# A two-layer decoder on eight cores: first loads on two queues, score order of the first pair, copies ahead of gates, and an earlier split of the expert weights

## What was changed

The first loads go out on two queues: SyncE issues the pairs, the identity, the mask and the cross weights in a new order, and ScalarE issues the first layer's weights, their bias columns and the head rows. Identity, weights and columns get semaphores of their own. In step 0 the chain's scores of pair 0 come ahead of its values. GpSimd's memset of the cross keys waits for the normalisation of pair 1. In step 12 ScalarE takes the chain's pieces ahead of the experts', and in the first quarter of step 13 VectorE and TensorE do. The split of the expert weights runs from step 6, quarter 1, to step 7, quarter 0, and not in the four quarters of step 7.

```diff
-EARLY = 16 * 4
+EARLY = 16 * 2
...
     def prepare_scalar(self, act):
-        act.wait_ge(self.early_loaded, EARLY)
+        act.wait_ge(self.ident_loaded, 16)
...
+    def load_weights(self, eng):
         d = self.dram
+        eng.dma_start(self.w[:, :, :], d["w"]).then_inc(self.core.early_w_loaded if self.base == 0 else self.loaded, 16)
+        eng.dma_start(self.cols[:, :], d["cols"]).then_inc(self.core.early_loaded if self.base == 0 else self.loaded, 16)
...
     def transpose_xn(self, pe, p):
...
         if p == 0:
-            pe.wait_ge(self.core.early_loaded, EARLY)
+            pe.wait_ge(self.core.ident_loaded, 16)
...
             if back:
                 back.weigh_values(pe, back_pair, 2)
                 yield True
+            if early and t == 0:
+                front.multiply_scores(pe, front_pair, [0, 1])
+                yield True
             if front:
                 front.project_v(pe, front_pair)
                 yield True
...
         if r == 3:
-            if early:
+            if early and t > 0:
                 front.multiply_scores(pe, front_pair, [0, 1])
...
-    def setup_gpsimd(self, pool):
+    def setup_gpsimd(self, pool, last_xn):
+
+        pool.wait_ge(last_xn, 2)
         pool.memset(self.k_wide[:, :, :, :, :, :], 0.0).then_inc(self.zeroed, 1)
...
                     core.load_pair(sync, d["x"], 0)
-                    core.load_constants(sync, d["identity"], d["head_rows"])
-                    self0.load_weights(sync)
+                    core.load_identity(sync, d["identity"])
+                    core.load_pair(sync, d["x"], 1)
                     self0.load_mask(sync)
-                    core.load_pair(sync, d["x"], 1)
+                    cross0.load_raw(sync, 0)
+                    core.load_pair(sync, d["x"], 2)
                     self0.setup_sync(sync)
-                    for pair in range(2, PAIRS):
-                        core.load_pair(sync, d["x"], pair)
+                    core.load_pair(sync, d["x"], 3)
+                    cross0.load_raw(sync, 1)
                     cross0.setup_sync(sync)
...
-                    if step == 7:
-                        moe.split_gpsimd(pool, r)
+                    if (step, r) in ((6, 1), (6, 2), (6, 3), (7, 0)):
+                        moe.split_gpsimd(pool, (r + 3) % 4)
...
                     if (step, r) == (-1, 0):
+                        self0.load_weights(act)
+                        core.load_head_rows(act, d["head_rows"])
                         core.prepare_scalar(act)
...
-                    write_quarter([phase.scalar(act, t, r) for phase, t in active(step)])
-                    if step == 7:
-                        moe.split_scalar(act, r)
+                    parts = [phase.scalar(act, t, r) for phase, t in active(step)]
+                    write_quarter(parts[::-1] if step == 12 else parts)
+                    if (step, r) in ((6, 1), (6, 2), (6, 3), (7, 0)):
+                        moe.split_scalar(act, (r + 3) % 4)
...
-                    write_quarter([phase.vector(dve, t, r) for phase, t in active(step)])
+                    parts = [phase.vector(dve, t, r) for phase, t in active(step)]
+                    write_quarter(parts[::-1] if (step, r) == (13, 0) else parts)
...
-                    write_quarter([phase.tensor(pe, t, r) for phase, t in active(step)])
+                    parts = [phase.tensor(pe, t, r) for phase, t in active(step)]
+                    write_quarter(parts[::-1] if (step, r) == (13, 0) else parts)
```

More of the change, by code:

```diff
@@ L91, in __init__ @@
         self.x_loaded = [self.sem(f"x_loaded{p}") for p in range(PAIRS)]
-        self.early_loaded, self.consts_ready, self.filled = (
-            self.sem(what) for what in ("early_loaded", "consts_ready", "filled"))
+        self.ident_loaded, self.early_w_loaded, self.early_loaded, self.consts_ready, self.filled = (
+            self.sem(what) for what in ("ident_loaded", "early_w_loaded", "early_loaded", "consts_ready", "filled"))
         self.stats_ready, self.moments_ready, self.var_ready, self.rstd_ready = (
@@ L141, in normalise, with load_identity, load_head_rows @@
         return last
-    def load_constants(self, sync, identity, head_rows):
-        sync.dma_start(self.ident[:, :], identity).then_inc(self.early_loaded, 16)
-        sync.dma_start(self.head_rows[:, :], head_rows).then_inc(self.early_loaded, 16)
+    def load_identity(self, sync, identity):
+        sync.dma_start(self.ident[:, :], identity).then_inc(self.ident_loaded, 16)
+    def load_head_rows(self, act, head_rows):
+        act.dma_start(self.head_rows[:, :], head_rows).then_inc(self.early_loaded, 16)
     def load_pair(self, sync, x, pair):
@@ L241, in __init__ @@
             core.sem(f"{name}_{what}") for what in ("loaded", "prepared", "projected", "b_out_ready"))
-        self.weights_loaded = core.early_loaded if order == 0 else self.loaded
-        self.scaled = core.sem(f"{name}_scaled")
+        self.scaled, self.w_scaled = core.sem(f"{name}_scaled"), core.sem(f"{name}_w_scaled")
         if relative is not None:
@@ L260, in __init__ @@
         self.banks_probsT = psum[:, 6:8, :].rearrange("p b c -> p (b c)")
-    def load_weights(self, sync):
+    def load_weights(self, eng):
         d = self.dram
-        sync.dma_start(self.w[:, :, :], d["w"]).then_inc(self.weights_loaded, 16)
-        sync.dma_start(self.cols[:, :], d["cols"]).then_inc(self.weights_loaded, 16)
+        eng.dma_start(self.w[:, :, :], d["w"]).then_inc(self.core.early_w_loaded if self.base == 0 else self.loaded, 16)
+        eng.dma_start(self.cols[:, :], d["cols"]).then_inc(self.core.early_loaded if self.base == 0 else self.loaded, 16)
     def load_mask(self, sync):
@@ L305, in scale_weights @@
     def scale_weights(self, dve):
-        dve.wait_ge(self.weights_loaded, EARLY if self.base == 0 else 16 * self.loads)
-        dve.tensor_tensor(self.k_bias[:, :], self.core.head_rows[:, :], self.cols[:, 1:2].to_broadcast([C, QUADS]), ALU.mult)
-        last = dve.tensor_copy(self.bv_wide[:, :], self.cols[:, 2:3].to_broadcast([C, TOK]))
-        if self.scale_q != 1.0:
[L310 to L314, removed]
+        if self.base == 0:
+            dve.wait_ge(self.core.early_w_loaded, 16)
+        else:
+            dve.wait_ge(self.loaded, 16 * self.loads)
+        if self.scale_out != 1.0:
+            dve.tensor_scalar(self.w[:, 3, :], self.w[:, 3, :], self.scale_out, None, ALU.mult)
+        if self.scale_q != 1.0:
+            dve.tensor_scalar(self.w[:, 0, :], self.w[:, 0, :], self.scale_q, None, ALU.mult).then_inc(self.w_scaled, 1)
+        if self.base == 0:
+            dve.wait_ge(self.core.early_loaded, EARLY)
+        if self.scale_q != 1.0:
+            dve.tensor_scalar(self.cols[:, 0:1], self.cols[:, 0:1], self.scale_q, None, ALU.mult)
+        dve.tensor_copy(self.bv_wide[:, :], self.cols[:, 2:3].to_broadcast([C, TOK]))
+        dve.tensor_tensor(self.k_bias[:, :], self.core.head_rows[:, :], self.cols[:, 1:2].to_broadcast([C, QUADS]),
+                          ALU.mult).then_inc(self.scaled, 1)
     def setup_vector(self, dve):
@@ L382, in project_qk @@
         if p == 0:
-            pe.wait_ge(self.scaled, 1)
+            if self.scale_q != 1.0:
+                pe.wait_ge(self.w_scaled, 1)
+            else:
+                pe.wait_ge(self.scaled, 1)
         wait_for(pe, self.s.x_ready, n - 2)
@@ L905, in setup_sync @@
         d = self.dram
-        for which, source in enumerate((d["wq"], d["wv"])):
-            sync.dma_start(self.raw[:, which, :], source).then_inc(self.raw_loaded[which], 16)
         sync.dma_start(self.w_k[:, :], d["wk"]).then_inc(self.loaded, 16)
@@ L912, in setup_sync, with load_raw @@
         sync.dma_start(self.mask_raw[:, :], self.causal[:, 0:CTX]).then_inc(self.loaded, 16)
-    def setup_gpsimd(self, pool):
+    def load_raw(self, sync, which):
+        source = (self.dram["wq"], self.dram["wv"])[which]
+        sync.dma_start(self.raw[:, which, :], source).then_inc(self.raw_loaded[which], 16)
+    def setup_gpsimd(self, pool, last_xn):
+        pool.wait_ge(last_xn, 2)
         pool.memset(self.k_wide[:, :, :, :, :, :], 0.0).then_inc(self.zeroed, 1)
@@ L1270, in __init__ @@
         self.raw = [sb(what + "_raw", [C, E * F_TILES, 128], first=at - 2, last=at - 1) for what in ("gate", "up")]
-        self.w_hi = [sb(what + "_hi", [C, E * F_TILES, 128], F32R, at - 1, at + 4) for what in ("gate", "up")]
-        self.w_lo = [sb(what + "_lo", [C, E * F_TILES, 128], F32R, at - 1, at + 4) for what in ("gate", "up")]
+        self.w_hi = [sb(what + "_hi", [C, E * F_TILES, 128], F32R, at - 2, at + 4) for what in ("gate", "up")]
+        self.w_lo = [sb(what + "_lo", [C, E * F_TILES, 128], F32R, at - 2, at + 4) for what in ("gate", "up")]
         self.rank = sb("rank", [TOK, E], first=at - 1)
@@ L2198, in _ @@
                     if (step, r) == (0, 2):
-                        cross0.setup_gpsimd(pool)
```

(1 more changed line is left out.)

## What the kernel has to compute

```python
# x: (64, 128, 128), ctx_1024: (64, 77, 128), all float32
x = x + _L0_attn_ref(_layernorm(x), ...)     # causal, 16 heads of 8
x = x + _L0_xattn_ref(_layernorm(x), ctx_1024, ctx_1024, ...)   # causal, 16 heads of 64
x = x + _L0_ffn_ref(_layernorm(x), ...)      # 8 experts of 256, two chosen per token
x = x + _L1_attn_ref(_layernorm(x), ...)     # relative bias, 16 heads of 8
x = x + _L1_xattn_ref(_layernorm(x), ctx_1024, ctx_1024, mask_SxS2_bk1, ...)  # 16 heads of 8
x = x + _L1_ffn_ref(_layernorm(x), ...)      # gated columns, top 1 of 16
```

## Where the time went without the edit

| | us |
|---|---|
| median of 3 runs (430.72 to 431.01) | 430.85 |
| profiled execution, its own time | 429.37 |
| its span on the slowest core (cores 423.2 to 427.5) | 427.5 |
| TensorE matmul busy | 369.1 (86%) |
| VectorE busy | 319.6 (75%) |
| ScalarE busy | 225.4 (53%) |
| GpSimd busy | 197.7 (46%) |

### Profiler output for the unedited kernel

The page is one execution under the profiler, slowest core; times in us unless marked ns, Lnnn a source line. Parts: engine busy times, 40 slices in busy tenths (PEclk is TensorE's granted clock), DMA queues, the critical chain, the costliest instruction groups (busy, mean ns, idle before and its releaser), DMA issues.

```text
span 427.5 us, 8828 instructions; the slowest of 8 cores (423.2 to 427.5 us)
## 1 busy us (share of the span) xinstructions
PE 369.1 (86%) x3329; PEld 299.0 (70%) x3329; DVE 319.6 (75%) x743; ACT 225.4 (53%) x377; POOL 197.7 (46%) x242
## 2 busy tenths in 40 slices
PE   2658969889999998979999997967989899978784
PEld 1336647678898987869999997844657677655564
DVE  3689977588886876775667674588999988872885
ACT  2559834554535456262222223245989888866431
POOL 5596762321223364130244432175766756742542
PEclk9969997999999998999999998996999999998998
DMA  6500000000630000020058640000000000000001
GB/s 136 179 0 2 2 2 0 2 10 2 172 132 2 2 1 2 2 66 2 13 100 97 76 100 0 2 2 2 7 9 10 2 10 2 2 2 2 0 12 40
DMA packets 13206, 12.83 MB, mean 30 GB/s; under 512 B 4219, under 2 KB 11563, under 8 KB 12780
## 3 DMA queue, kind: packets, MB, share of 16 engines
q1 hardware_dynamic: 13164, 12.26, 13.1%
HBM read 9.64 MB, written 2.62 MB: 29 GB/s over the span
## 4 chain that ended last, share of the span: by engine, by line
PE 61%; DVE 21%; issue 9%; ACT 6%; DMA 1%; POOL 1%; SPq 0%; POOLq 0%; DVEq 0%; ACTq 0%
PE banks L431 7%; PE banks L1370 7%; PE banks L420 4%; PE banks L1355 3%; PE banks L447 3%; PE banks L1356 3%; PE banks L1357 3%; PE banks L1084 3%; PE banks L1048 3%; PE banks L1059 3%; DVE narrow_b_row_max L566 2%; PE banks L1073 2%; DVE narrow_b_scores L560 2%; PE banks L1025 2%; DVE narrow_a_scores L560 2%
## 5 line engine op out<-in xcount | busy, mean ns | idle before, releaser
L354 POOL TENSOR_TENSOR narrow_b_scores<-narrow_b_scores,narrow_b_row_max 128x1024 f32<-128x1024 f32 (+1 forms) x32 | 49.7, 1563 | 17.8 <-DVE narrow_b_row_max L566 17.8
L1415 ACT ACTIVATE moe_gate<-banks 128x512 f32<-128x512 f32 x32 | 19.1, 598 | 62.1 <-PE banks L1357 62.1
L973 POOL TENSOR_TENSOR cross_probs<-cross_exps,cross_inv_sums 128x616 f32<-128x616 f32 x16 | 19.5, 1219 | 62.7 <-DVE cross_inv_sums L1241 62.7
L431 PE MATMUL banks<-ident,narrow_b_scores 128*128 128x128 f32 (+1 forms) x256 | 36.4, 288 | 5.3 <-ACT narrow_b_scores L484 4.2
L1481 DVE TENSOR_TENSOR moe_hidden<-moe_gate,banks 128x512 f32<-128x512 f32 x32 | 22.0, 686 | 25.1 <-ACT moe_gate L1415 24.8
L431 PEld LDWEIGHTS banks<-ident,narrow_b_scores 128*128 128x128 f32 (+1 forms) x256 | 29.3, 149 | 15.3 <-ACT narrow_b_scores L484 8.2
L490 ACT COPY narrow_b_probsT<-banks 128x1024 f32<-128x1024 f32 (+1 forms) x32 | 32.4, 1012 | 11.9 <-PE banks L431 11.6
L354 POOL TENSOR_TENSOR narrow_a_scores<-narrow_a_scores,narrow_a_row_max 128x1024 f32<-128x1024 f32 x16 | 30.2, 1898 | 15.0 <-DVE narrow_a_row_max L566 15.0
L1370 PE MATMUL banks<-moe_wd,moe_hidden 128*128 128x128 f32 x256 | 35.0, 281 | 0.8 <-DVE moe_hidden L1481 0.5
L1370 PEld LDWEIGHTS banks<-moe_wd,moe_hidden 128*128 128x128 f32 x256 | 31.8, 195 | 1.6 <-issue 0.8
L484 ACT ACTIVATE narrow_b_scores<-narrow_b_scores 128x1024 f32<-128x1024 f32 (+1 forms) x32 | 28.7, 897 | 6.9 <-POOL narrow_b_scores L354 6.7
(11 more groups left out here) (276 smaller groups left out, 1105.5 us busy)
## 6 DMA issues: line engine op xcount, KB each, us to landing
bias_lines<-self_line SPq DMA_DIRECT2D x1, 2048.0 KB, 23.9
moe_gate_raw<-in_moe_gate SPq DMA_DIRECT2D x1, 1024.0 KB, 7.1
moe_up_raw<-in_moe_up SPq DMA_DIRECT2D x1, 1024.0 KB, 10.6
moe_wd<-in_moe_down SPq DMA_DIRECT2D x1, 1024.0 KB, 12.2
self_bias<-bias_lines SPq DMA_DIRECT2D x1, 1024.0 KB, 7.6
x_all<-in_x SPq DMA_DIRECT2D x4, 128.0 KB, 4.2
self_w<-in_self_w SPq DMA_DIRECT2D x2, 256.0 KB, 3.2
cross_w_raw<-in_cross_wq SPq DMA_DIRECT2D x1, 512.0 KB, 7.5
```

The costliest lines, as they stand in the source:

```text
L354: pool.tensor_tensor(scores, scores, self.buf.row_max[:, chunk, :].unsqueeze(2).to_broadcast([TOK, 8, self.KL]), ALU.subtract).then_inc(se ...
L431: last = pe.transpose(self.banks_probsT[0:self.KL, h * TOK:(h + 1) * TOK], self.buf.scores[:, chunk, h, 0:self.KL], self.core.ident[:, :])
L973: pool.tensor_tensor(self.probs[:, r % 2, :, :], self.exps[:, r % 2, :, :], self.inv_sums[:, r % 2, :].unsqueeze(2).to_broadcast([TOK, 8, ...
```

## Measured

Faster: a run takes 1.3% less time than it did.

The changed kernel takes 426.70 us (median of 4 runs, 425.90 to 427.62), the kernel before 430.93 us in the same comparison: ratio 0.9872, 95% interval 0.9828 to 0.9916. The forecast was 424.8 us, in a range of 421.5 to 428.5.

What follows compares the result with a forecast made beforehand. It took TensorE to bound most of the span, with the change acting where another wait ends last. Start 2.0, split 1.5, copies 1.5 and scores 1.1 sum to 6.1 us: 430.85 to 424.8 us, range 421.5 to 428.5.

Steps and rivals of the forecast that it cites:

- putting ScalarE's copies first: Handover from experts to second chain: query and key copies first remove most of TensorE's wait but push gates back; 1.5 us gain.
- the lower clock of one down projection behind the wait: Handover to the second chain: the down projection after TensorE's wait for the keys takes 1.64 us at a lower clock.
- The split of the expert weights: Handover from cross-attention to experts: moving the split's last piece off the experts' first normalisation, 2.64 against 0.60 us; counted 1.5 us.
- a collision a step earlier: Handover to the experts: the moved split may collide one step earlier, so 1.5 us was counted and not 2.0.
- The start: First loads to first subtraction: earlier transposes 1.5 us, scores first and later memset up to 2.4; 2.0 of 3.9 us counted.
- let the transposes begin when the normalised pair is done: Start: with the identity on its own semaphore, TensorE's first transposes begin at 5.42 and not 6.97; 1.5 us gain.
- pair 0's scores ahead of its values: Start: scores first and the memset behind pair 1's normalisation bring the first mask addition sooner; up to 2.4 us gain.
- Scores ahead of the last down projection in step 13: Handover to the second chain: scores at 281.18 put ahead of a 1.16 us down projection start 1.1 us sooner.

## Looking back

### Why the prediction was right in the time and wrong at the start

**The main cause is the place of ScalarE's copies in step 12.** With that one edit alone the kernel took 427.41 us against 430.5, where the whole change took 426.70 against 430.93. The stretch from the experts' 25th product to the last gained 5.01 us on the mean core with the edit alone, and 4.64 us with the whole change, where four cores of the profiled execution ran at a lower clock. Before, ScalarE took the second chain's query and key copies (2.3 us) behind an expert gate, and TensorE, whose next instruction needed the keys, stood idle for 2.88 us; a quarter later it waited another 1.04 us for the value copy. With the copies ahead of the gates the first wait is 0.59 us and the second is gone, on every core.

**The forecast had this mechanism and mis-sized it.** It counted 1.5 us for putting ScalarE's copies first, on the ground that gates pushed back would hold up the experts. They did not: with the copies first, the query and key copies run while TensorE still has a down projection of 1.05 us and the next expert's matmuls in hand. It read the wait from the 1.83 us that the keys alone have on the chain, where the idle time was 2.88 us, and left out the second wait. And it named the lower clock of one down projection behind the wait, but set no term for what that clock costs. In the windows of the kernel before, TensorE's clock falls behind the wait:

```profile
258.00:262.00 4.00, 2.51 (x22) 2.31 (x21) 2.46 (x5) 2.05 (x5) 1.82 (x3) 1.00 0.00 0
262.00:266.00 4.00, 2.61 (x15) 2.61 (x16) 0.60 (x3) 1.34 (x3) 0.00 (x0) 0.76 0.00 0
266.00:270.00 4.00, 4.00 (x30) 4.00 (x30) 1.74 (x5) 0.60 (x1) 0.73 (x1) 0.82 0.00 0
```

and on the slowest core of the changed kernel it does not:

```profile
254.00:258.00 4.00, 3.67 (x32) 3.47 (x30) 2.34 (x5) 2.59 (x6) 2.20 (x3) 1.00 0.00 0
258.00:262.00 4.00, 3.74 (x33) 3.74 (x33) 1.93 (x5) 1.39 (x4) 0.73 (x1) 1.00 0.00 0
```

The first busy figure is TensorE's, the third from the right the granted clock (1.00 is 2.4 GHz; a lower mean in these stretches means that part of them ran at 1.2 GHz). Before, two cores kept the full clock here and took 21.5 us from the 25th product to the last; the six whose clock fell took 23.0 to 24.4. With the copies first and nothing else changed, all eight take 18.0; with the whole change cores 0 to 3 do, and cores 4 to 7, whose granted clock had fallen to 0.81 already ahead of these waits, take 18.5 to 18.8. So the idle waits were worth 3.5 us, and the clock behind them a further 1.6 to 2.9 us where it fell.

**The split of the expert weights** was forecast at 1.5 us and gave 2.96, the same with its move alone. The collision was read rightly: the experts' first normalisation fell from 2.72 to 0.59 us on every core once GpSimd's last subtraction no longer ran beside it. This trace agrees with the Trainium skill, "GPSIMD Engine Reference", section 1 (Specifications), by which GpSimd shares its interfaces to on-chip memory with VectorE and contends with VectorE instructions in a two-port mode or with two inputs there; in which mode this normalisation ran no run here shows. What the term left out is again the clock: on five cores the 16 matmuls behind that normalisation took 3.3 to 3.5 us and not 1.95, which is 0.9 us in the mean of the cores. The 0.5 us that the forecast took off for a collision a step earlier did not stay either: the pieces cost 0.5 us there (mean of the cores), and that was won back before the normalisation.

**The start was forecast to gain 2.0 us and lost about 1.1 us by the first subtraction, of which 0.6 was left further on.** Its changes alone make the kernel slower, 432.93 us against 430.5, if only just clear of the noise. Two steps failed.
- The forecast let the transposes begin when the normalised pair is done, at 5.42 us, and took that end of the normalisation as fixed. The new queue moved it: with the 256 KB of weights issued at 0.73 us beside pair 0, pair 0 is used at 4.8 us and not at 3.0, and the transposes begin at 7.3 us and not at 6.4 (means of the cores). With the weights issued on the same queue behind the identity, pair 0 is used at 3.6 us on the mean core and the first subtraction starts 1.3 us sooner; that kernel took 423.22 us. So the weights' transfer made 1.2 of the 1.9 us; where the rest comes from stays open. The trace agrees with the Trainium skill, "DMA: Bandwidth & Descriptors", section "Issuing engines are not separate DMA queues": transfers started by different engines interleave on the same DMA engines.
- The forecast gave up to 2.4 us more to pair 0's scores ahead of its values, with the memset out of the way. The first mask addition did come 2 us sooner, but it was not what the subtraction waited for. Scores ahead of values pushed back the values, pair 1's transposes and ScalarE's cast of the cross weights, and GpSimd splits those weights ahead of its first subtraction. With the scores put back the split began at 16.8 us and not at 18.8 (means of the cores), and the subtraction came 0.66 us sooner although the mask addition came 2.3 us later. With the scores ahead and the weights behind the identity, the mask addition comes 3.0 us sooner than in the kernel before and the subtraction only 0.2 us. The forecast named this split but took 1.9 us off for it where the whole gain went. Scores put back and weights on one queue were not run together.

**Scores ahead of the last down projection in step 13** were forecast at 1.1 us and gave nothing: from the experts' last product to the fourth bias addition the changed kernel is 0.1 us slower. The timeline of VectorE in the kernel before:

```profile
281.22 0.69 DVE L1465 TENSOR_TENSOR moe_weighted<-banks,moe_dense 128x512 f32<-128x512 f32 x1 [0.57 <-PE banks L1370]
...
282.29 2.36 DVE L560 TENSOR_TENSOR narrow_b_scores<-banks,self_bias 128x1024 f32<-128x1024 f32 x2 [0.38 <-PE banks L420]
...
287.94 2.00 DVE L139 TENSOR_SCALAR narrow_b_xn<-x_all,moments,rstd 128x128 f32<-128x128 f32 x2
```

and in the changed kernel:

```profile
273.42 1.23 DVE L571 TENSOR_TENSOR narrow_b_scores<-banks,self_bias 128x1024 f32<-128x1024 f32 x1 [0.69 <-PE banks L431]
274.56 0.68 DVE L1483 TENSOR_TENSOR moe_weighted<-banks,moe_dense 128x512 f32<-128x512 f32 x1
275.16 1.22 DVE L571 TENSOR_TENSOR narrow_b_scores<-banks,self_bias 128x1024 f32<-128x1024 f32 x1
...
279.67 2.46 DVE L139 TENSOR_SCALAR narrow_b_xn<-x_all,moments,rstd 128x128 f32<-128x128 f32 x2
```

The first addition starts 0.95 us sooner after the experts' last product, near the forecast's 1.1, but the experts' weighting (0.68 us) now stands between it and the second, where it stood ahead of both, so that the second and third come only 0.35 us sooner. The normalisation behind them took 2.46 us beside GpSimd's subtraction, where it took 2.00, and that used up the rest. The reversal moved the work of VectorE, which paces this stretch, and removed none of it.

**The end gave 1.1 us back.** Up to the last layer the mean core is 6.4 us ahead, close to the forecast sum of 6.1, but by luck, as errors cancel: measured less forecast, the start is +3.1 us, the copies -3.1, the split -1.5, step 13 +1.2. In the last layer TensorE's clock falls at different moments on different cores. The windows of the changed kernel's slowest core:

```profile
380.00:385.00 5.00, 4.24 (x17) 3.27 (x16) 1.06 (x4) 1.61 (x2) 1.40 (x3) 0.50 0.00 0
385.00:390.00 5.00, 5.00 (x32) 3.54 (x30) 1.42 (x8) 1.21 (x2) 0.00 (x0) 0.50 0.00 0
```

and of its core 0:

```profile
380.00:385.00 5.00, 4.65 (x39) 2.87 (x43) 1.94 (x10) 1.31 (x3) 0.50 (x3) 0.78 0.00 0
385.00:390.00 5.00, 4.30 (x36) 2.74 (x36) 2.80 (x12) 2.26 (x6) 0.62 (x1) 0.88 0.01 3
```

From the last layer's second pair to the end, the slowest core takes 63.45 us and core 0 59.18; in the profiled execution of the kernel before no core takes more than 59.4. The metric is the slowest core, and in the two profiled executions it gained 3.1 us (427.5 to 424.4) where the mean of the cores gained 5.3. Over more executions the mean core gains 4.6 us: 421.7 us in the four of the changed kernel, 426.3 in 23 of the kernel before. One core far behind the others is also seen in some runs of the kernel before (its slowest core was up to 7.6 us above the median core) and in the kernel with the start's changes alone (64.22 us on one core), so it is not shown to come from this change; what sets these falls off in the last layer stays open.

### What to carry to other kernels

When the engine that paces a stretch waits for another engine, look at what that engine does just before: a few short copies, 2.7 us in all, put ahead of work with slack were worth 5 us in their stretch here, as two idle waits shrank and the clock no longer fell behind them. A load moved to a second queue was not free here: the pair that it ran beside was there 1.2 us later for it. So keep the first-needed transfer alone, and check what else stands in the queue of the engine behind the instruction that you bring forward. Work on GpSimd was dear here where VectorE was on the chain at the same time: 2.1 us for one subtraction.

### What the runs showed that was not expected

An idle wait of 2.9 us on TensorE cost a second time: where the granted clock fell behind it, 1.6 to 2.9 us more on the following products, and which cores fell differed within one execution. A wait of only 1.7 us, for the experts' first normalisation, was followed by the same on five cores. A normalisation of 0.59 us took 2.72 beside a GpSimd subtraction of 2.34, on all eight cores. And 256 KB issued on a second queue at the same moment made 1.2 of the 1.9 us by which a 128 KB load was used later.
